# A fused macaron block: scores and logits as 64-row matmul pairs over two PSUM banks, and maxima by pairs of query blocks

**Profiler page.** How to read it: one execution, slowest core, us unless ns; L and a number is a source line. 1 busy time by engine, 2 the same in 40 slices (tenths; PEclk the granted TensorE clock), 3 DMA queues, 4 the chain that set the end, 5 groups by cost and what they waited for, 6 DMA issues and landing times.

```text
span 66.5 us, 2148 instructions; the slowest of 8 cores (64.7 to 66.5 us)
## 1 busy us (share of the span) xinstructions
PE 58.8 (88%) x769; PEld 43.4 (65%) x769; DVE 47.9 (72%) x145; ACT 41.3 (62%) x94; POOL 25.9 (39%) x69
## 2 busy tenths in 40 slices
PE   2971499999999999999999999997999998997950
PEld 1731299989788767565685454973773994895930
DVE  4343476888869999999999999920657235998740
ACT  0603564352965697889816999354999974766400
POOL 2873494167795899900000000400082920431000
PEclk9999955999999999999999999999999999999999
DMA  0768500000000000000000000000000000000121
GB/s 0 174 121 194 149 9 0 0 0 5 10 0 0 0 0 20 0 0 0 0 10 0 0 0 0 10 0 0 10 0 0 0 10 0 0 0 0 48 80 39
DMA packets 2206, 1.48 MB, mean 22 GB/s; under 512 B 498, under 2 KB 2196, under 8 KB 2196
## 3 DMA queue, kind: packets, MB, share of 16 engines
q1 hardware_dynamic: 1764, 1.14, 7.4%
q10 hardware_dynamic: 432, 0.20, 1.1%
HBM read 1.07 MB, written 0.26 MB: 20 GB/s over the span
## 4 chain that ended last, share of the span: by engine, by line
PE 76%; DMA 8%; DVE 8%; issue 2%; ACTq 1%; ACT 1%
PE banks L303 71%; DMA x_rows<-x 8%; PE banks L335 4%; PE banks L473 2%; DVE q_parts L666 1%; DVE ln_bn L623 1%; DVE ln_xn L632 1%; DVE k_rows L674 1%; DVE back_hu L655 1%; DVE back_h L644 1%; ACTq L490 1%; ACTq L489 1%; ACT mixed L566 1%; DVE x_att L704 1%; DVE y L660 0%
## 5 line engine op out<-in xcount | busy, mean ns | idle before, releaser
L680 DVE TENSOR_REDUCE m_part<-banks 128x4 f16<-128x512 f32 (+3 forms) x36 | 20.2, 619 | 0.3
L562 ACT ACTIVATE probs<-banks 128x512 f32<-128x512 f32 x36 | 18.6, 618 | 1.2 <-PE banks L303 1.1
L303 PE MATMUL banks<-k_diag,q_rows 128*128 128x512 f16 (+3 forms) x40 | 11.4, 348 | 0.0
L303 PE MATMUL banks<-q_rows,k_diag 128*128 128x512 f16 (+1 forms) x40 | 11.3, 357 | 0.0
L781 POOL TENSOR_SCALAR inner_var<-inner_mv 128x1 f32<-128x1 f32 x4 | 0.9, 222 | 22.8 <-DVE inner_mv L627 22.8
L303 PE MATMUL banks<-probs,v_diag 128*32 128x128 f32 (+1 forms) x320 | 9.1, 263 | 0.5 <-issue 0.4
L303 PEld LDWEIGHTS banks<-probs,v_diag 128*32 128x32 f32 x320 | 8.0, 109 | 1.5 <-issue 0.8
L785 POOL TENSOR_TENSOR ln_rstd<-ln_var,neg_half 128x1 f32<-128x1 f32 x12 | 6.8, 566 | 0.7
L303 PEld LDWEIGHTS banks<-k_diag,q_rows 128*128 128x128 f16 x40 | 3.7, 97 | 3.9 <-issue 1.1
L335 PE MATMUL banks<-ident,ln_xn 128*128 128x128 f32 x12 | 3.5, 303 | 3.1 <-DVE ln_xn L632 3.1
L781 POOL TENSOR_SCALAR ln_var<-ln_mv 128x1 f32<-128x1 f32 x12 | 2.8, 238 | 8.1 <-DVE ln_mv L627 8.1
(11 more groups left out here) (113 smaller groups left out, 123.9 us busy)
## 6 DMA issues: line engine op xcount, KB each, us to landing
out<-y SPq DMA_DIRECT2D x4, 64.0 KB, 2.0
x_rows<-x ACTq DMA_DIRECT2D x3, 64.0 KB, 4.4
wg_i<-wg SPq DMA_DIRECT2D x1, 192.0 KB, 4.2
wu_i<-wu SPq DMA_DIRECT2D x1, 192.0 KB, 4.9
wd_i<-wd SPq DMA_DIRECT2D x1, 192.0 KB, 5.6
x_rows<-x SPq DMA_DIRECT2D x1, 64.0 KB, 2.2
wq_f<-wq SPq DMA_DIRECT2D x1, 64.0 KB, 5.3
wo_f<-wo SPq DMA_DIRECT2D x1, 64.0 KB, 4.8
```

The source lines that it names most:

```text
L303: return mm(ps, w, x, start=start, stop=True, skip_group_check=True)
L562: return activate(probs[i][:, e, :], bank("logits", i, e), ACT.Exp)
L680: return v.tensor_reduce(o, bank("scores", i, c)[:, 0:ROWS * (z - a)].rearrange("p (a u b k) -> p a b u k", a=PAIRS, b=IN_PAIR, k=KB), AX. ...
```

**Old kernel.**

| quantity | value |
|---|---|
| device time, median of 3 runs (lowest to highest) | 68.7 us (68.5 to 68.91) |
| time of the profiled execution, and its span on the slowest core | 68.28 us, 66.5 us |
| spans of the 8 cores | 64.7 to 66.5 us |
| TensorE (PE) busy | 58.8 us, 88%, 769 matmuls |
| VectorE (DVE) busy | 47.9 us, 72% |
| ScalarE (ACT) busy | 41.3 us, 62% |
| GpSimd (POOL) busy | 25.9 us, 39% |

**Reference program.**

```python
def layernorm(x):            # over the last axis, eps 1e-5, no gain
    return (x - mean(x)) / sqrt(var(x) + 1e-5)

def ffn(x, w_gate, w_up, w_down):                 # weights are integers / 127
    return (silu(x @ w_gate.T) * (x @ w_up.T)) @ w_down.T   # 128 -> 384 -> 128

def attn(x, Wq, bq, Wk, bk, Wv, bv, ln_g, ln_b, Wo, bo):
    q, k, v = x @ Wq + bq, x @ Wk + bk, x @ Wv + bv
    # 16 query heads of 8 channels in 4 groups over 4 key/value heads
    logits = einsum('bghnd,bmhd->bghnm', q / sqrt(8), k)
    attn = softmax(where(causal, logits, -1e10))
    out = einsum('bghnm,bmhd->bghnd', attn, v)     # heads back in h, g, d order
    return (layernorm(out) * ln_g + ln_b) @ Wo + bo

# x: 8 x 512 x 128, float32
x = x + 0.5 * ffn(layernorm(x), w_gate, w_up, w_down)
x = x + attn(layernorm(x), ...)
x = x + 0.5 * ffn(layernorm(x), w_gate, w_up, w_down)
```

**Patch.** Keys and queries are laid out in two halves of 64 partitions, one for each pair of heads, where all four heads stood in all 128 before. A product for scores or logits is now two matmuls with 64 contraction rows each, on partitions 0 to 63 and 64 to 127, into two neighbouring banks; both masks are added in the same way. `rmax` and `exp` read both banks in one instruction of up to 1,024 elements per partition: 24 `rmax` where there were 40, and 20 `exp` where there were 36. Maxima are turned and copied for each pair of query blocks, in two half copies of 256 columns: 16 copies on ScalarE where there were 4 of 512. `logits`, `exp` and `mix` go by pairs of query blocks as well, so every `mix` matmul has 64 moving columns, and there are 576 of them where there were 320. Pairs of banks are (0,1), (2,3) and (4,5). Row tiles 2 and 3 of the input come in one transfer that SyncE issues second, before the weights. `k_low` becomes one operation on all rows, the masks and the key weights get a second copy for the other half, and the warm-up matmuls are 40 of 128 columns where there were 19 of 256. All four order tables are new; attention takes the tiles in the order 2, 0, 1, 3 where it was 1, 2, 0, 3. The code for a copy of the maxima on VectorE (`m_half`) is there but no order table names it.

```diff
-WARM_COLUMNS = 256
+WARM_COLUMNS = 128
...
+    q_spread.2/6 q.3/4 v.2/5 scores.2.6/0 k.3/6 scores.2.7/2 v.0/5 v.1/4 scores.2.5/0 mturn.1.1/6 scores.2.1/2 scores.2.4/4
+    scores.2.3/0 v.3/3 q_spread.3/6 scores.0.0/2 scores.2.2/4 mturn.2.1/1 mturn.0.0/6 scores.2.0/2 logits.2.1.1/0 scores.0.2/4
+    scores.3.6/2 logits.2.1.2/0 scores.3.3/4 mturn.2.0/6 mix.2.1.1 scores.3.0/2 logits.0.0.0/0 logits.2.0.2/4 logits.2.0.0/0
+    mturn.0.1/6 scores.1.0/4 scores.3.2/2 mix.2.0.2 logits.2.1.0/0 scores.3.4/4 mturn.1.0/6 mix.2.0.0 logits.0.1.0/2 mix.2.1.2
+    logits.2.0.1/0 scores.3.5/4 logits.1.1.0/2 mix.2.1.0 scores.3.1/0 logits.1.0.0/4 mix.2.0.1 scores.3.7/2 logits.1.1.1/0
+    mturn.3.0/6 mix.0.0.0 mix.0.1.0 oturn.2/4 mturn.3.1/5 logits.1.0.1/2 logits.3.0.2/0 mix.1.1.1 mix.1.0.0 mix.1.1.0 mix.1.0.1
+    logits.3.0.3/2 logits.3.1.3/4 oturn.0/0 oturn.1/1 turn.inner.2/6 logits.3.1.2/2 mix.3.0.2 turn.inner.0/6 proj.2/0
+    turn.inner.1/1 logits.3.1.1/4 logits.3.0.1/2 proj.0/1 proj.1/6 mix.3.1.2 logits.3.1.0/4 logits.3.0.0/0 mix.3.0.3 mix.3.1.1
+    mix.3.0.1 mix.3.1.3 mix.3.1.0 mix.3.0.0 turn.ln3.2/4 oturn.3/1 turn.ln3.1/3 turn.ln3.0/0 gate.back.2/4 turn.inner.3/6
+    up.back.2/1 proj.3/6 gate.back.0/2 gate.back.1/5 up.back.0/6 up.back.1/4 down.back.2.0/1 turn.ln3.3/0 down.back.0.0/2
...
+    v_copy.1 m_rows.1.1 v_copy.3 spread_copy.3 m_rows.2.1 m_rows.0.0 exp.2.1.1 exp.2.1.2 m_rows.2.0 exp.0.0.0 exp.2.0.2 exp.2.0.0
+    m_rows.0.1 exp.2.1.0 m_rows.1.0 exp.0.1.0 exp.2.0.1 exp.1.1.0 exp.1.0.0 o_copy.2 exp.1.1.1 m_rows.3.0 o_copy.0 m_rows.3.1
+    exp.1.0.1 exp.3.0.2 o_copy.1 exp.3.0.3 exp.3.1.3 turned.inner.2 exp.3.1.2 turned.inner.1 turned.inner.0 exp.3.1.1 exp.3.0.1
+    exp.3.1.0 exp.3.0.0 o_copy.3 high.ln3.2 high.ln3.0 high.ln3.1 tanh.back.2 turned.inner.3 tanh.back.0 tanh.back.1 silu_table.0
...
+    rmax.2.6 rmax.2.7 rmax.2.5 rmax.2.1 rmax.2.4 rmax.2.3 m_all.2.1 rmax.0.0 rmax.2.2 rmax.2.0 rmax.0.2 m_all.2.0 rmax.3.6
+    rmax.3.3 rmax.3.0 rmax.1.0 rmax.3.2 rmax.3.4 rmax.3.5 rmax.3.1 m_all.3.0 rmax.3.7 m_all.3.1 recip.2 attend.2 stats.inner.2
+    recip.0 aggr.inner.2 attend.0 stats.inner.0 recip.1 aggr.inner.0 attend.1 stats.inner.1 aggr.inner.1 x_att.2 x_att.0 x_att.1
+    stats.ln3.2 stats.ln3.1 aggr.ln3.2 aggr.ln3.1 stats.ln3.0 aggr.ln3.0 norm.ln3.1 norm.ln3.2 norm.ln3.0 low.ln3.2 recip.3
...
+HALF = P // PAIRS
+SLOT_ROWS = IN_PAIR * HD
+M_ROW = KB
+LAST_SLOT = M_ROW + IN_PAIR
+UNIT = BANK // WIDE
+PAIR_COLUMNS = 2 * ROWS
+AT_ONCE = BANK // PAIR_COLUMNS
...
+        _mine = range(SLOT[_s], SLOT[_s] + (PAIRS if _s[0] in ("scores", "logits") else 1))
+        BEFORE[_s] = [_last[b] for b in _mine if b in _last]
+        _last.update({b: _s for b in _mine})
...
+    return [(t, a, min(a + UNIT, t + 1)) for t in range(PER_TILE * i, PER_TILE * i + PER_TILE) for a in range(0, t + 1, UNIT)]
+
+
...
+def units(i, p):
+
+    n = 2 * i + p + 1
+    return [tuple(range(u, min(u + AT_ONCE, n))) for u in range(0, n, AT_ONCE)]
 
 
...
-        k_diag = sb("k_diag", [PAIRS, BLOCKS, IN_PAIR, KB], F16)
+        k_diag = sb("k_diag", [BLOCKS, IN_PAIR, KB], F16)
 
...
-        m_part = sb("m_part", [BLOCKS, H, TILES], F16)
+        m_part = sb("m_part", [BLOCKS, H, 2], F16)
         m_all = sb("m_all", [BLOCKS, H], F16)
-        probs = [sb(f"probs{i}", [len(prob_parts(i)), BANK]) for i in range(TILES)]
+        probs = [sb(f"probs{i}", [2, i + 1, PAIRS, BANK]) for i in range(TILES)]
...
+        def banks(*step):
+
+            return psum[:, SLOT[step]:SLOT[step] + PAIRS, :]
+
...
             sp.dma_start(x_rows[:, 0, :], x[0:P, :]).then_inc(landed["x0"], 16)
+            sp.dma_start(x_rows[:, 2:4, :], x[2 * P:4 * P, :].rearrange("(i p) d -> p i d", p=P)).then_inc(landed["x2"], 16)
             sp.dma_start(wg_i[:, :], wg).then_inc(landed["wg"], 16)
...
-                if BEFORE[step] and BEFORE[step][0] != "warm" and freed_by(BEFORE[step]) not in known:
-                    pe.wait_ge(*after(*freed_by(BEFORE[step])))
+                for earlier in dict.fromkeys(BEFORE[step]):
+                    if earlier[0] != "warm" and freed_by(earlier) not in known:
+                        pe.wait_ge(*after(*freed_by(earlier)))
+                    if earlier[0] == "mturn" and ("m_half", *earlier[1:]) in NTH:
+                        pe.wait_ge(*after("m_half", *earlier[1:]))
...
-                pe.wait_ge(*after("k_diag", a // PER_TILE))
+                pe.wait_ge(*after("k_diag", (z - 1) // PER_TILE))
+                if PER_TILE * ((z - 1) // PER_TILE) > a:
+                    for j in range(a // PER_TILE, (z - 1) // PER_TILE):
+                        pe.wait_ge(*after("k_diag", j))
                 pe.wait_ge(*after("spread_copy", i))
-                pe.wait_ge(*after("masks", 2))
-                ps, n = begin("scores", i, c), ROWS * (z - a)
-                last = part(ps[:, 0:n], q_rows[:, t, :, :], k_diag[:, :, a:z, :, :], start=True)
+                pe.wait_ge(*after("half_masks", 0))
+                pe.wait_ge(done["masks"], 3)
+                begin("scores", i, c)
+                ps, n = banks("scores", i, c), WIDE * (z - a)
+                for p in range(PAIRS):
+                    r = slice(HALF * p, HALF * p + HALF)
+                    last = part(ps[:, p, 0:n], q_rows[r, t, :, :], k_diag[r, a:z, :, :], start=True)
                 if z == t + 1:
-                    last = part(ps[:, 0:n].rearrange("p (a u b k) -> p a u b k", a=PAIRS, b=IN_PAIR, k=KB)[:, :, z - a - 1, :, :], mask_s[:, :],
-                                eye[:, 0:KB].unsqueeze(1).unsqueeze(1).to_broadcast([P, PAIRS, IN_PAIR, KB]))
-                return last
-
-            def mturn(i):
-
-                if NTH["mturn", i] == 1:
+                    for p in range(PAIRS):
+                        r = slice(HALF * p, HALF * p + HALF)
+                        last = part(ps[:, p, n - WIDE:n], mask_s[r, :], eye[r, 0:KB].unsqueeze(1).to_broadcast([HALF, IN_PAIR, KB]))
+                return last
+
+            def mturn(i, p):
+
+                if NTH["mturn", i, p] == 1:
                     pe.wait_ge(*after("ident16", 0))
-                pe.wait_ge(*(after("m_all", i) if i else after_all("rmax", 0, score_parts(0))))
-                ps = begin("mturn", i)
-                for j in range(PER_TILE):
-                    last = part(ps[3 * KB:3 * KB + H, ROWS * j:ROWS * j + ROWS], m_all[:, PER_TILE * i + j, :], ident16[:, :], start=True)
-                return last
-
-            def logits(i, e):
-
-                pe.wait_ge(*after("m_rows", i))
-                ps = begin("logits", i, e, known=[("m_rows", i)])
-                for u, a, c in prob_parts(i)[e]:
-                    n, t = width(i, u), max(2 * u, PER_TILE * i)
-                    last = part(ps[:, c:c + n], k_diag[:, a, 2 * u:2 * u + 2, :, :], q_rows[:, t:PER_TILE * (i + 1), :, :],
-                                start=(c == 0))
-                    if 2 * u >= PER_TILE * i:
-                        last = part(ps[:, c:c + 2 * ROWS], mask_t[:, :],
-                                    eye.rearrange("p (t q) -> p t q", t=2).unsqueeze(2).to_broadcast([P, 2, G, KB]))
-                return last
-
-            def mix(i, n):
-
-                u, a = KEY_BLOCKS[i][n]
-                e, c = EXP_OF[i, u, a]
-                pe.wait_ge(*after("exp", i, e))
-                pe.wait_ge(*after("v_copy", u // 2))
-                if FIRST_MIX[i] == n and i != MIX_ORDER[0]:
+                pe.wait_ge(*(after("m_all", i, p) if ("m_all", i, p) in NTH else after_all("rmax", i, of_pair(i, p))))
+                ps = begin("mturn", i, p)
+                for j in range(2):
+                    for a in range(PAIRS):
+                        r = HALF * a + M_ROW
+                        last = part(ps[r:r + IN_PAIR, ROWS * j:ROWS * j + ROWS],
+                                    m_all[:, PER_TILE * i + 2 * p + j, IN_PAIR * a:IN_PAIR * a + IN_PAIR], ident16[:, :], start=True)
+                return last
+
+            def logits(i, p, e):
+
+                pe.wait_ge(*after("m_rows", i, p))
+                if ("m_half", i, p) in NTH:
+                    pe.wait_ge(*after("m_half", i, p))
+                begin("logits", i, p, e, known=[("m_rows", i, p)])
+                ps, t = banks("logits", i, p, e), PER_TILE * i + 2 * p
+                for n, u in enumerate(units(i, p)[e]):
+                    c = slice(PAIR_COLUMNS * n, PAIR_COLUMNS * n + PAIR_COLUMNS)
+                    for a in range(PAIRS):
+                        r = slice(HALF * a, HALF * a + HALF)
+                        last = part(ps[:, a, c], k_diag[r, 2 * u:2 * u + 2, :, :], q_rows[r, t:t + 2, :, :], start=(n == 0))
+                    if 2 * u == t:
+                        for a in range(PAIRS):
+                            r = slice(HALF * a, HALF * a + HALF)
+                            last = part(ps[:, a, c], mask_t[r, :],
```

(107 more changed lines are left out.)

109 lines of the change are left out of this document (52 added, 57 removed).

**Effect.**

| quantity | before | after |
|---|---|---|
| device time, median (lowest to highest) | 68.69 us (68.5 to 68.91) | 70.66 us (70.56 to 70.76) |
| time of the profiled execution, span of its slowest core | 68.28, 66.5 us | 70.75, 69.0 us |
| spans of the 8 cores | 64.7 to 66.5 us | 67.4 to 69.0 us |
| TensorE matmuls | 769 | 1118 |

The account below looks back on a forecast made before the run. The prediction took the end to be set by what stays, the maxima and exponentials, while TensorE gains. Input, VectorE stage, last mixes, then banks and copies: 68.7 - 0.6 - 0.5 - 0.9 + 0.5 = 67.2 us, 8 in 10 between 65.0 and 69.8.

Parts of the forecast that it names:

- the step that failed: End of attention: the last mixes follow the exponentials more closely and are spread out, a gain of 0.9 us.
- the extra mix matmuls: TensorE: 256 more mix instructions cost up to 8.7 us at 34 ns each, about 4 at half that.
- The 64-row pairs side by side: TensorE scores and logits: the halves run side by side, so columns may cost half of 0.30 us per 512.
- this gain would not reach the end: Attention: TensorE gains, but the end is set by what stays; maxima save 0.5 us, exponentials about 0.4.
- two full engines: Middle of attention: two engines full at once; from 36 to 40 us TensorE 4.00, VectorE 3.93, ScalarE 3.90 of 4.00.
- The earlier input: Start of the path: an earlier transfer of the input tile saves perhaps 0.6 us before the gate weights limit.
- The middle of attention: The VectorE stage gives 0.5 us; fewer pairs of banks and the added copies cost 0.5 us.
- The copies: ScalarE: sixteen copies of 256 columns take 5.9 us where four of 512 took about 2.3; 3 us more work.
- strongest case for a slower kernel: Attention: three bank pairs make VectorE and ScalarE wait, copies make ScalarE the limit; about 70 us; slower by over 0.5%: 0.25.

**Why the prediction was wrong.**

The forecast was 67.2 us, faster by 1.5; the kernel took 70.66, slower by 2.0, outside the range that ended at 69.8.

**The main cause, and the step that failed.** The prediction said that the last mix matmuls (probabilities times values) would follow the last exponentials more closely and give 0.9 us. That stretch cost 2.7 us instead, 3.3 where it had been 0.6 (medians of the cores). The prediction priced the extra mix matmuls only by the time that TensorE works on them, 34 ns each or half of that. The work itself was cheap: 196 of them in 3.00 us are 15 ns. What it put at nothing is the supply of instructions. The change turned the 128 mix matmuls of the last row tile into 240, which with their weight loads run at nearly twice the rate of instructions. Ahead of the last five of them TensorE stood still for 1.6 to 1.9 us on every core, with the last exponential done; on the slowest core ScalarE waited 3.58 us where it had waited 0.62. Joining the mixes of the last tile alone in the changed kernel brought it from 70.7 to 68.81 us (ratio to the kernel before 1.003, 0.998 to 1.007); splitting them alone in the kernel before made that 70.73 us (1.029, 1.018 to 1.040), as much as the whole change.

A second, smaller loss came with it. Right behind the standstill five cores of the changed kernel, the slowest among them, were granted half clock for 3.4 us and took 11.4 us from the last copy of mixed sums to the end, the three others 10.75. It was gone with the last tile joined. The standstill alone does not bring it about: with the last tile split in the kernel before, the clock stayed full there on all cores. What else it takes stays open.

**What the standstill is.** No semaphore ends it in the profile. Such gaps recur 121 to 126 matmuls apart among the mixes of the changed kernel, and when 20 warm-up matmuls were taken out at the start, the short gap that stands 126 matmuls ahead of the standstill moved by 19 and the long one left the mixes. (That kernel still took 70.01 us: 0.3 to 0.9 us of a gap stayed among its last mixes, and its last exponential started 0.8 us later.) A 16 KB transfer of the instruction queue starts 2.3 to 2.9 us ahead of its end, on every core of the changed kernel and of both kernels with split mixes. Once attention is under way, two such transfers never start less than 3.3 us apart on a core, while TensorE runs 126 mixes with their weight loads in 2.07 us; the 128 wide mixes at the end of the kernel before take 3.49 us and have no gap. So TensorE ran out of instructions; this is inferred from place, count and transfers, since no run changed the fetching itself. The Trainium skill, "Runtime: NRT & Kernel Launch", section on instruction fetch mechanics, says that instructions are refilled in blocks of 16 KiB, 256 instructions, by a DMA queue of the sequencer's own. The trace agrees with the block, at about 252 between gaps. The same section calls the cost of crossing a block mostly hidden; here 1.3 to 2.0 us of it showed, and the measurement decides.

**The 64-row pairs side by side: right.** Eight matmuls of 64 rows and 256 columns run in 0.61 us, with 0.27 for one: 49 ns from one to the next, where matmuls of 256 columns over 128 rows stood 0.11 us apart in the kernel before. All products of scores and logits together, masks left out, kept TensorE busy for 15.6 us where they had taken 22.7.

**That this gain would not reach the end: right.** The prediction spoke of two full engines in the middle of attention, but its own figures show three, TensorE, VectorE and ScalarE, and two of them kept their load. Maxima and exponentials read the same elements and cost nearly the same: all maxima together 21.2 us against 21.9, exponentials 17.9 against 18.6. The Trainium skill, "TensorEngine Tiling (Array Packing)", section on performance considerations, warns that tiling speeds up TensorE but not the emptying of PSUM, and that this may become the limit. The trace agrees: TensorE's products fell by 7.1 us, the last exponential started only 0.4 us sooner (52.5 us, from 52.9).

**The earlier input: right, and mis-sized to the safe side.** The tile on the chain landed at 4.71 us in place of 7.16, and the first score started 1.05 us earlier where 0.6 was forecast. By the last exponential 0.65 us of it had gone.

**The middle of attention, forecast at 0.5 us gained by VectorE and 0.5 lost by fewer pairs of banks and more copies: a loss of 1.1 us.** From the first score to the start of the last exponential the changed kernel took 34.6 us where the kernel before took 33.5 (medians of the cores). VectorE, which had hardly a gap before, waited for scores three times, 2.2 us in all, on every core at full clock. On the four cores that were granted half clock for 3.4 us near 30 us it waited four times, 2.8 to 3.0 us. With the last tile's mixes joined, first score to last exponential took 34.1 to 34.3 us on the five cores at full clock there and 34.9 to 35.1 on the three at half. In that kernel the clock costs about 0.85 us where it falls, and about 0.6 us of the loss comes at full clock too. In the changed kernel itself the two groups of cores touch (33.5 to 34.8 and 34.6 to 35.4 us). How the rest divides between banks, copies and the new order of steps stays open. The copies came to 5.8 us where four had been 2.3; the prediction's own figures give 3.6 us more for them, and it went on with 3. Sixteen copies in the kernel before cost 1.2 us, yet moving four of them to VectorE in the changed kernel (with 20 warm-ups fewer in both) gave nothing (70.31 against 70.01 us). The prediction's strongest case for a slower kernel, bank refills and copies for 70 us, came near the measured time by luck: with all pairs and copies in place and only the last mixes joined, 68.81 us remained.

**What to carry to other kernels.**

Count instructions as well as engine time wherever small matmuls follow each other without a wait at the end of a stage: nearly doubling them in the last row tile changed TensorE's work on them little (3.9 us for 3.5) and cost over 2 us by a standstill. Look for idle time put down to "issue" and ask how many instructions lie since the last such gap. Relief for one of several full engines was worth little by itself here, and the wait behind the last item of the stage weighed more than the stage's average load.

**What the runs showed of the hardware.**

- Mix matmuls of 32 output rows run at 15 ns each with 64 columns (196 in 3.00 us) and at 27 ns with 128 (128 in 3.49 us). At 15 ns TensorE stood still again and again, for 0.15 to 2.0 us, mostly 121 to 126 matmuls apart and, the long ones, 2.3 to 2.9 us behind the start of a 16 KB transfer of instructions. At 27 ns there was no such gap at the end of the stage.
- Taking work off TensorE can lower its clock. With all mixes joined it was busy 1.97 of 3 us from 29 to 32 us on core 3, which kept full clock and took 66.2 us; two cores that fell to half clock for 10 us (a mean of 0.924 and 0.925) took 68.7 and 68.3 us. From first score to last exponential 3.4 us at half clock cost about 0.85 us and 10 us cost 1.7. With 30 filler matmuls all eight cores had 1.000, but the fillers cost 2.7 us there, more than the clock gave back: 71.63 us against 70.34.
- A maximum over two banks, 1024 elements, takes 1.22 us, and an exponential over two 1.03 us; over one bank they took 0.68 and 0.61. The instruction saved is worth 0.14 to 0.19 us by duration, but only about 0.04 by the totals (0.7 us for 16 instructions, for maxima and for exponentials), since the ends overlap.
- An engine that is idle for a third of the time can still be on the path, if it stands between a freed buffer and the next item: 3.3 us of fillers at most, put where all mixes were joined, made that kernel 1.3 us slower although the clock rose.
